# A graph kernel: five normalising activations behind one score, or behind three scores from one step earlier

### What does this kernel compute?

```python
for l in range(2):
    out_self = x @ Ws[l] + bs[l]
    neigh = x[row] @ Wn[l] + bn[l]
    logits = x[col] @ Wa[l, :D] + neigh @ Wa[l, D:] + ba[l]
    score = sigmoid(logits)[:, None]
    agg = segment_sum(neigh * score, col)
    ssum = segment_sum(score, col)
    h = gelu(out_self + agg / (ssum + 1e-06)) + x
    x = layer_norm(h, gamma[l], beta[l])       # (h - mu) * rsqrt(var + eps) * g + b
x0 = layernorm(x0 + x)
h = x0 @ kernel
out = layernorm(x0 + relu(segment_sum(edge_weight * h[dst], src) + bias))
```

### What does the change do?

The five normalising activations of a chunk (one for each tile) stood together behind the score of step 15 past the chunk's end. Now two stand behind the score of step 14, two behind that of step 15 and one behind that of step 16. The semaphore norm_ok, which gamma on VectorE waits for at offset 17, is raised after the last one. In the ending, where there are no more scores, the five stand in a row as before.

```diff
-    S_PARTS = [(7, "gelu"), (15, "norm")]
+    S_PARTS = [(7, "gelu"), (14, "norm0"), (15, "norm2"), (16, "norm4")]
...
             act.wait_ge(spread_ok, c + 1)
-            for k in range(JT):
+            first = {"norm0": 0, "norm2": 2, "norm4": 4}[kind]
+            for k in range(first, min(JT, first + 2)):
                 t = j * JT + k
                 last = nc.scalar.activation(xs[:, t, :], xs[:, t, :], ACT.Identity, bias=nmr[:, c % 2, k:k + 1], scale=rstd[:, c % 2, k:k + 1])
-            last.then_inc(norm_ok, 1)
+            if kind == "norm4":
+                last.then_inc(norm_ok, 1)
...
                 elif item[0] == "residual":
-                    scalar_part(act, "norm", item[1])
+                    for kind in ("norm0", "norm2", "norm4"):
+                        scalar_part(act, kind, item[1])
```

### What does the profiler show before the change?

One profiled execution on the slowest core, in us unless ns is written; L12 is line 12 of the kernel. 1 busy time (PEld: TensorE's weight loads), 2 busy tenths in 40 slices (PEclk: granted clock), 3 DMA queues, 4 the chain that ended last, 5 costly groups with the idle time before them and its releaser, 6 DMA issues.

```text
span 925.3 us, 21391 instructions
## 1 busy us (share of the span) xinstructions
PE 746.0 (81%) x8760; PEld 633.6 (68%) x8760; DVE 771.1 (83%) x1153; ACT 557.0 (60%) x983; POOL 64.8 (7%) x69
## 2 busy tenths in 40 slices
PE   6482247786777878999988997599999999999992
PEld 3381247776767867899978886577777777777761
DVE  6056699999999988767689788988999999999946
ACT  0105657667677766877796875466555555555544
POOL 0054000000001000000012001200000000000003
PEclk9776558989999989999999999599999999999996
DMA  6521000000000000100000000000000000000002
GB/s 188 149 76 33 1 1 1 1 2 1 1 1 2 2 1 26 31 15 2 1 1 1 2 1 1 2 1 2 2 2 1 0 0 0 0 0 1 2 1 72
DMA packets 23860, 14.57 MB, mean 16 GB/s; under 512 B 2436, under 2 KB 23138, under 8 KB 23783
## 3 DMA queue, kind: packets, MB, share of 16 engines
q1 hardware_dynamic: 15833, 8.40, 3.1%
q10 hardware_dynamic: 5870, 2.57, 1.0%
q0 software_dynamic: 2080, 2.51, 0.9%
HBM read 11.86 MB, written 6.40 MB: 20 GB/s over the span
## 4 chain that ended last, share of the span: by engine, by line
PE 39%; DVE 39%; ACT 7%; issue 6%; ACTq 4%; POOL 4%; DMA 0%; DVEq 0%; PEldq 0%; POOLq 0%
DVE hot L1010 17%; PE ps L624 13%; DVE score_bufs L1027 10%; PE ps L540 10%; PE ps L604 7%; PE ps L613 5%; ACTq L918 3%; DVE nb L1167 2%; POOL arena L470 2%; DVE stats L1073 1%; POOL rstd L454 1%; ACT score_bufs L801 1%; ACT xs L813 1%; ACT L801 1%; PE ps L519 1%
## 5 line engine op out<-in xcount | busy, mean ns | idle before, releaser
L540 PE MATMUL ps<-nb,score_bufs 125*125 125x129 f32 x2500 | 316.8, 282 | 69.7 <-DVE score_bufs L1027 68.2
L540 PEld LDWEIGHTS ps<-nb,score_bufs 125*125 125x125 f32 x2500 | 294.5, 192 | 86.8 <-DVE score_bufs L1027 74.3
L1010 DVE TENSOR_TENSOR hot<-edge_pairs,iota 128x3200 f16<-128x3200 bf16 (+1 forms) x252 | 318.9, 1311 | 24.7 <-PE ps L519 11.9
L801 ACT ACTIVATE score_bufs<-ab,nb 125x625 f32<-125x625 f32 x250 | 198.3, 819 | 52.3 <-PE ps L540 51.4
L1027 DVE TENSOR_TENSOR score_bufs<-score_bufs,arena 125x625 f32<-125x625 f32 x250 | 193.7, 802 | 38.0 <-ACT score_bufs L801 37.2
L624 PE MATMUL ps<-arena,hcur 125*128 125x500 f32 (+1 forms) x350 | 146.4, 545 | 0.2 <-ACT arena L858 0.2
L858 ACT COPY arena<-ps 125x500 f32<-125x500 f32 (+1 forms) x175 | 86.2, 537 | 82.7 <-PE ps L613 82.1
L787 ACT CAST arena<-ps 125x450 uint8<-125x450 f32 x189 | 84.7, 526 | 64.7 <-PE ps L519 64.7
L850 ACT ACTIVATE arena<-ps 125x450 f32<-125x450 f32 x189 | 90.0, 527 | 54.0 <-PE ps L604 53.6
L604 PEld LDWEIGHTS ps<-nb,hot 128*128 128x128 f16 x3150 | 94.6, 97 | 27.4 <-issue 17.0
L604 PE MATMUL ps<-nb,hot 128*128 128x50 f16 x3150 | 97.7, 186 | 17.4 <-DVE nb L1167 11.2
(11 more groups left out here) (121 smaller groups left out, 438.1 us busy)
## 6 DMA issues: line engine op xcount, KB each, us to landing
xs<-in_x_dram ACTq DMA_DIRECT2D x1, 1562.5 KB
edge_blocks<-in_src_dram SPq DMA_DIRECT2D x1, 1561.0 KB
edge_blocks<-in_dst_dram SPq DMA_DIRECT2D x1, 1561.0 KB
edge_blocks<-in_edge_weight_dram SPq DMA_DIRECT2D x1, 1561.0 KB
out_dram<-so SPq DMA_DIRECT2D x6, 250.0 KB
hot<-in_x_dram SPq DMA_DIRECT2D x1, 1250.0 KB
nb<-in_dst_dram SPq DMA_DIRECT2D x1, 390.6 KB
nb<-in_x_dram SPq DMA_DIRECT2D x1, 312.5 KB
```

The costliest lines, as they stand in the source:

```text
L540: last = pe.matmul(ps[0:P, SUM_BANK[c] + k // 3, (k % 3) * (D + 1):(k % 3 + 1) * (D + 1)], SC[n % RING][:, k * P:(k + 1) * P], nbl[:, r, 0 ...
L801: nc.scalar.activation(SC[n % RING], ab[:, j * JC:(j + 1) * JC], ACT.Sigmoid, bias=NB[l][:, r, B:B + 1]).then_inc(B_s, 1)
L1010: return nc.vector.tensor_tensor(to.rearrange("q w (v u) -> q w v u", u=2), at.rearrange("q (w u) -> q w u", u=2).unsqueeze(2).to_broadcas ...
```

### What were the times without the change?

| | |
|---|---|
| median of 3 runs | 930.07 us (929.16 to 931.79) |
| the profiled execution | 927.07 us, span 925.3 us |
| PE busy | 746.0 us (81%) |
| DVE busy | 771.1 us (83%) |
| ACT busy | 557.0 us (60%) |
| L813, the normalising activations | x50, 20.3 us, 486 ns each; idle before them 4.9 us, all for POOL nmr L456 |
| L801, scores | x250, 198.3 us, 819 ns each; idle before them 52.3 us, 51.4 of it for PE L540 |
| L1027, products | x250, 193.7 us, 802 ns each; idle before them 38.0 us, 37.2 of it for ACT L801 |
| L540, matmuls of the steps | x2500, 316.8 us; idle before them 69.7 us, 68.2 of it for DVE L1027 |
| granted TensorE clock, mean | 0.917 of full speed |

### What was predicted before the run?

The prediction took VectorE to bound the first three chunks and TensorE the stretch from 380 to 480 us. Four chunks' 4.8 us, within a sum of 4.5 to 5.5, gave 934.9 us, range 931.0 to 938.0.

### What happened to the run time?

Change in run time: +0.28%.

The changed kernel takes 932.14 us (median of 22 runs), the kernel before, over as many, 929.55 us. The ratio is 1.0028, with a 95% interval of 1.0017 to 1.0040: 1.6 to 3.7 us slower. One of the 22 runs of the changed kernel took 1858.86 us; it is in the median, where it moves 932.01 to 932.14 us, and left out of the ratio. Ratios here compare all the other runs of both kernels, so they can differ a little from the quotient of two medians.

What follows compares the result with a forecast made beforehand.

Steps and rivals of the forecast that it cites:

- Nothing makes nmr earlier: At the fifth chunk's norm, GpSimd would still finish nmr at 421.7 us although the first pair stands a step earlier.
- a wait of 2.2 us: Behind step 14, whose score ends at 419.53 us, ScalarE's first pair would wait until 421.7; before, it waited 0.59 us.
- I make that step 18 late by about 1.2 us: After the fifth chunk's norm, gamma follows product 17 and holds product 18, making that step about 1.2 us late.
- Four such chunks give 4.8 us: The fourth, fifth, eighth and ninth chunks, taken as alike, would together lose 4.8 us.
- forecast chain: After nmr at 421.7 us: score 15 held to 422.7, products 15, 16 and 17 at 424.4, 426.1 and near 427.4.
- the product of step 15 was put at 421.2 us: Fifth chunk: this product would be ready at 424.4 us in the changed kernel instead of 421.2.
- TensorE lose 0.7 us: Fifth chunk: TensorE wants the product of step 15 at about 423.7 us, gets it at 424.4, losing 0.7 us.
- The first three chunks, counted as zero: From 190 to 350 us VectorE is busy 151 of 160 us, so a ScalarE block there costs almost nothing.
- The sixth and seventh chunk, put at 0 to 0.5 us each: Norms at 480.4 and 486.9 us, after 0.6 us waits; nearly full VectorE hides some loss: 0 to 0.5 us each.
- No gain to set against it except a few tenths: Whole kernel: spreading takes nothing off ScalarE's work; the only gain is a few tenths in the first chunks.
- The way named for the opposite outcome: Ring absorbs the wait, shorter blocks remove stalls: six chunks give back 2 to 3 us, 927.5 us; faster: 0.10.
- the ring of scores: Four score buffers let ScalarE be only a few steps ahead of TensorE; absorbing the longer wait was the opposite case.

### Why the direction was right and the size too large

The forecast was 934.9 us, 4.8 us over the time before, with 0.73 on slower by more than 0.3%. Measured were 932.14 us against 929.55, 1.6 to 3.7 us slower. The ratio of 1.0028 lies within 0.3%, to which 0.17 was given.

The main cause of the slower time is the earlier place of the first pair, from the fourth chunk on. GpSimd's nmr comes when it came before, since VectorE's statistics did not move. ScalarE reaches the block one step sooner and waits 2.2 us instead of 0.6 in the four isolated chunks (the fourth, fifth, eighth and ninth, whose norms stand alone), and the score of step 15, which filled that time before, now comes after the wait. Two runs show it. With all five activations kept together and only moved one step earlier the kernel took 933.31 us against 928.47 (ratio 1.0051, 1.0035 to 1.0068). With the 2, 2, 1 split kept and started at the old place it took 924.37 us against 928.47 (0.9966, 0.9951 to 0.9981). From the fourth gelu to the tenth, where six norms wait for nmr, the earlier place cost 5.43 us with the five together and 5.41 us with the split. With the statistics moved up and the split left alone, the wait at the ninth chunk was 0.59 us shorter, and the chunk's loss was 0.59 us smaller.

"Nothing makes nmr earlier", and a wait of 2.2 us: right. The profile after shows 2.19 to 2.28 us in the four isolated chunks, and the idle time ahead of all normalising activations rose from 4.9 to 12.9 us.

The step that failed is "I make that step 18 late by about 1.2 us", and with it the sum "Four such chunks give 4.8 us". The delay was 0.69 us a chunk, 2.75 us for the four (1.38 with the fourth and fifth, 0.68 and 0.69 with the eighth and ninth). The mechanism was right; the distances of its chain were too large. The forecast chained whole durations: 0.97 us for a pair and 0.82 for a score, which is 1.79 from one product to the next. In the profile after, the first pair starts at 424.38, the score of step 15 at 425.17 and the second pair at 425.87, so a pair takes 0.79 us of the chain and a score 0.70, and products 15 and 16 start 1.48 us apart. From the norm's start, product 15 ends after 2.43 us (forecast 2.7), product 16 after 3.91 (forecast 4.4) and product 17 after 4.99 (forecast 5.7). Before, product 17 ended 4.31 us after the norm's start (424.49 plus 1.53, less 421.71). So the forecast chain made it 1.4 us late, which was written down as 1.2, and it came 0.68 us late. The difference is the 0.7 us by which the chain was too long. The kernel before already showed the distance: four scores in a row took 2.92 us there, not 4 times 0.82.

The Trainium skill says in "ScalarE: Activation LUTs", under "What ACT_TABLE_LOAD costs", that back-to-back activations overlap by about 93 ns; the trace agrees, with 0.88 us for a pair of 0.48 us each.

A reading beside the sum was wrong too: the product of step 15 was put at 421.2 us in the kernel before, but it is the last of four that end at 422.35. The forecast had TensorE lose 0.7 us waiting for it in the changed kernel; it waits 0.33 us there, and 0.20 us for the next. The rest of the delay lies in pauses too short to be listed: TensorE's six steps from step 16 on take 7.48 us, against 7.11 before.

The first three chunks, counted as zero since VectorE is full there: no cost is seen in the times. The change in those three alone ran at 0.9999 of the time before (0.9984 to 1.0013), and the change with those three moved back a step was still at 1.0035. Less than about 1 us could hide in these intervals.

The sixth and seventh chunk, put at 0 to 0.5 us each because VectorE carries two chunks' parts and hides some: the size was right, 0.54 us together, but the reason is not borne out. With the five kept together behind the earlier step the same two lost 2.45 us, though VectorE carried the same parts, so it is the split that keeps this low.

"No gain to set against it except a few tenths": true of the change as a whole, but the split on its own is worth more than was seen. Started at the old place, it removes the 0.47 us stall of TensorE, and the four isolated chunks gain 0.4 us each, the sixth and seventh 0.5 us together. The way named for the opposite outcome, that shorter blocks give back 2 to 3 us, is what that kernel shows (1.8 to 4.5 us faster). At the earlier place the ring of scores did not absorb the longer wait.

### What carries over to other kernels?

Before moving a block earlier, look at what ends the wait in front of it. If it waits already and its producer does not move, a place one step earlier makes the wait longer and pushes useful work of the same engine behind it; look at the producer first. Cutting a block into pieces between the steps of a pipeline paid here at the unchanged place. Test the cut and the move apart, because here they had opposite signs (about -2 us and +5 us). In a chain on one engine, add the distances from start to start of a row of the same instructions, not the durations.

### What was not expected of the hardware?

From the first gelu to the fourth, the four profiles with the norm behind step 14 in those chunks show 170.57 to 170.71 us, and the four with it behind step 15 show 168.91 to 169.37 us, yet the timed medians do not follow. In this stretch TensorE's granted clock falls at different places from profile to profile. Here is busy time by window of the kernel before (us of the window, then busy us of TensorE's matmuls and weight loads, VectorE, ScalarE and GpSimd, and the granted clock):

```profile
337.00:345.00 8.00, 7.78 (x87) 7.54 (x86) 5.70 (x6) 4.77 (x11) 1.50 (x2) 0.68 0.00 0
345.00:353.00 8.00, 5.40 (x84) 5.07 (x83) 7.36 (x9) 5.97 (x13) 0.00 (x0) 1.00 0.01 2
353.00:361.00 8.00, 5.21 (x81) 4.78 (x79) 8.00 (x10) 5.46 (x10) 0.00 (x0) 1.00 0.01 2
```

and of the changed kernel:

```profile
337.00:345.00 8.00, 6.46 (x85) 6.28 (x85) 5.87 (x8) 5.47 (x13) 1.85 (x2) 0.84 0.00 0
345.00:353.00 8.00, 5.40 (x60) 5.03 (x59) 6.80 (x8) 3.92 (x8) 0.00 (x0) 0.80 0.01 2
353.00:361.00 8.00, 7.47 (x103) 6.98 (x100) 7.00 (x7) 5.49 (x11) 0.00 (x0) 0.77 0.01 2
```

Before, the fall is over by 345 us; after, it lasts beyond 353 us. The place of the fall does not sort the stretches, however. The changed kernel with the statistics one step earlier, at 170.57 us, has it early, as before:

```profile
337.00:345.00 8.00, 6.90 (x74) 6.70 (x75) 5.07 (x6) 4.12 (x10) 0.55 (x2) 0.61 0.00 0
345.00:353.00 8.00, 5.40 (x72) 5.07 (x71) 8.00 (x9) 5.33 (x11) 0.00 (x0) 1.00 0.01 2
```

and the changed kernel with the first three chunks one step later, at 169.12 us, still has it late:

```profile
353.00:361.00 8.00, 6.26 (x82) 5.81 (x81) 8.00 (x9) 5.84 (x12) 0.00 (x0) 0.89 0.01 2
```

What makes the 1.4 us in the profiles, and why the timed runs don't show it, stays open. Part of it can be the choice of executions: the two profiled ones of the kernel before took 927.07 and 925.89 us, 2.5 and 2.8 us under the medians of 929.55 and 928.64, and that of the change in the first three chunks only 929.83 us, 1.1 over its median of 928.71. Executions of one kernel differ by several microseconds, and the time goes with the mean granted clock: of 48 timed ones of the kernel before, the two at 0.920 took 924.91 and 925.58 us, the eight at 0.911 from 927.71 to 931.31 us. From the fourth chunk's gelu to the tenth's, where TensorE is busy for 182 of 196 us at a granted clock of 1.00, the two profiles of one kernel agree within 0.01 us over 197.7 us, so differences of a tenth can be read there from single profiles.
